# Graph layers on one core: edge pairs processed once, with segment sums read from rings

**Profiler page.** The page is one execution under the profiler, slowest core; times in us unless marked ns, Lnnn a source line. Parts: engine busy times, 40 slices in busy tenths (PEclk is TensorE's granted clock), DMA queues, the critical chain, the costliest instruction groups (busy, mean ns, idle before and its releaser), DMA issues. The chain is left out here.

```text
span 4404.2 us, 98580 instructions
## 1 busy us (share of the span) xinstructions
PE 3817.0 (87%) x19982; PEld 3213.7 (73%) x19983; DVE 3007.7 (68%) x9989; ACT 1603.3 (36%) x4525; POOL 2615.3 (59%) x2791
## 2 busy tenths in 40 slices
PE   5999999989999999885777777754999999999995
PEld 4777777777777777674666666642999999999995
DVE  4444444456565565686777877776788888888888
ACT  0000000020000000384555555556555555555554
POOL 5777777737777777402777777721544544444543
PEclk7999999999999999996999999987999999999997
DMA  7888888827777777402443343311666666666663
GB/s 205 237 233 238 235 235 236 234 80 235 233 234 228 231 232 230 121 1 60 107 106 106 106 106 106 106 33 55 179 172 172 172 172 172 172 172 172 172 172 96
DMA packets 457429, 722.58 MB, mean 164 GB/s; under 512 B 76597, under 2 KB 347837, under 8 KB 457285
## 3 DMA queue, kind: packets, MB, share of 16 engines
q0 software_dynamic: 149696, 437.90, 37.1%
q1 hardware_dynamic: 259781, 239.79, 17.9%
q10 hardware_dynamic: 47808, 43.54, 2.8%
HBM read 664.35 MB, written 56.57 MB: 164 GB/s over the span
## 5 line engine op out<-in xcount | busy, mean ns | idle before, releaser
L357 POOL DMA_INDIRECT l_rows<-p_table,l_idx x664 | 629.8, 949 | 644.9 <-ACT l_idx L348 540.6
L348 ACT ACTIVATE l_idx<-src_t 128x2 int32 (+1 forms) x1341 | 264.3, 198 | 1524.3 <-DVE l_msg L703 772.8
L357 POOL DMA_INDIRECT l_rows<-x_table,l_idx x672 | 637.0, 948 | 271.3 <-issue 173.0
L357 POOL DMA_INDIRECT l_rows<-h_table,l_idx x664 | 643.4, 969 | 216.6 <-issue 172.5
L357 POOL DMA_INDIRECT l_rows<-in_x,l_idx x664 | 629.2, 948 | 219.5 <-issue 190.1
L364 DVE TENSOR_SCALAR l_hot<-iota,rel_t 128x128 f32<-128x128 f32 (+1 forms) x2672 | 678.6, 303 | 60.9 <-issue 53.1
L372 DVE TENSOR_TENSOR agg<-agg,l_seg 128x257 f32 (+1 forms) x1332 | 553.6, 416 | 173.3 <-issue 134.2
L1715 PE MATMUL l_p_core<-w,l_hidT 128*128 128x256 f32 x2656 | 626.6, 378 | 0.0
L1200 PE MATMUL l_seg<-l_rows,l_hot 128*128 128x257 f32 x1344 | 389.5, 416 | 201.3 <-DVE agg L372 182.8
L1715 PEld LDWEIGHTS l_p_core<-w,l_hidT 128*128 128x128 f32 x2656 | 502.1, 189 | 66.7
L459 PE MATMUL l_prod<-we,l_attr 128*128 128x256 f32 x1992 | 486.0, 380 | 4.9 <-DMA l_attr<-in_ea 4.9
(11 more groups left out here) (324 smaller groups left out, 7653.0 us busy)
## 6 DMA issues: line engine op xcount, KB each, us to landing
l_attr<-in_ea SPq DMA_DIRECT2D x664, 192.0 KB
l_attr<-in_ea SPq DMA_DIRECT2D x666, 64.0 KB
e_table<-l_made ACTq DMA_DIRECT2D x332, 128.0 KB
l_made<-e_table SPq DMA_DIRECT2D x332, 128.0 KB
l_rows<-x_table,l_idx POOLq DMA_INDIRECT x672, 2.8
l_rows<-in_x,l_idx POOLq DMA_INDIRECT x664
l_rows<-h_table,l_idx POOLq DMA_INDIRECT x664
l_rows<-p_table,l_idx POOLq DMA_INDIRECT x664
```

The source lines that it names most:

```text
L348: nc.scalar.activation(idx[:, j, :], table_cols(k.src_t, u), ACT.Copy).then_inc(idx_set, 1)
L357: nc.gpsimd.indirect_dma_start(rows[:, j, e, :], None, table, bass.IndirectOffsetOnAxis(idx[:, j, e:e + 1], 0)).then_inc(gathered[j], 16)
```

**Timings so far.**

| | before |
|---|---|
| median of 3 runs | 4408.58 us (4406.5 to 4416.78) |
| profiled execution, own time | 4406.01 us |
| its span | 4404.2 us |
| TensorE busy | 3817.0 us (87%) |
| VectorE busy | 3007.7 us (68%) |
| GpSimd busy | 2615.3 us (59%) |
| ScalarE busy | 1603.3 us (36%) |
| DMA | 722.58 MB, mean 164 GB/s |

**Reference program.**

```python
# mean
aggr = segment_sum(x[src], dst) / maximum(counts, 1)
out = aggr @ W_l.T + x @ W_r.T + b_r
# spline
e = edge_attr_384 @ W_edge.T + b_edge
h = x @ W_node.T + b_node
agg = segment_sum(e * h[src], dst)          # then silu and B-splines of agg
# ball
agg = segment_sum(logmap(x[src], x[dst]) * edge_weight[:, None], dst)   # then node work
# gate
ei = concatenate([x[src], edge_attr_64], -1)
core = maximum(ei @ W1 + b1, 0) @ W2 + b2
agg = segment_sum(sigmoid(ei @ Wg + bg) * core, dst)
```

**Change tried.** The mean, spline and gate stages gather and multiply each of the 313 pairs once, and the results are kept in rings: gathered rows of 32 pairs (mean), messages of 32 pairs (spline), and the high and low parts of messages of 24 pairs (gate). TensorE sums step s from ring entry p = s - window(s), whose place it computes in registers. Masks, segment sums and additions are still made for 332 steps; the last 19 come after the last pair. The setup stage is gone: its tables by pair are built at the start of the mean stage. `rel_t` is written step by step by ScalarE in the mean stage, `src_t` and `ew_t` (for the ball stage) in the spline stage. The weights are loaded between the attribute loads of the mean stage, one at every sixth pair. Loops are unrolled further (32 pairs on TensorE in mean, 24 in gate).

```diff
-PAIRS = NG + W - 1
+STEPS = NG + W - 1
+RING = 32
+GRING = 24
+BEHIND = W
+class Slots:                       # a word holds the ring places of 4 steps
+    def __call__(self, u, j):
+        place = 0 if isinstance(u, int) else j % SLOTS
+        if place == 0:
+            self.word = self.eng.value_load(self.k.slot_row[0:1, bass.DynSlice(u - self.lag, 1)], ...)
+        return self.eng.snap((self.word >> (SLOT * place)) & (2 ** SLOT - 1)).with_bounds(...)
+def pair_of(eng, s, w):
+    p = (w * -1) + s if isinstance(s, int) else s - w
+    return eng.snap(p).with_bounds(min_val=0, max_val=LAST)
+def ring_slot(eng, p):
+    return eng.snap(p & (RING - 1)).with_bounds(min_val=0, max_val=RING - 1)
...
 def edges_mean(nc, k, sb, ps, sem):
             def _(sp):
-                for u, i, j in pairs(sp, slots=S):
+                load_tiles(raw[:, 0, :, :], k.src, src_in)
...
+                weights, n = weight_loads(k, sp, loaded), 0
+                for u in range(NG):
                     wait(sp, multiplied, u + 1 - S)
-                    t = sp.value_load(k.tile_row[0:1, bass.DynSlice(u * G, 1)], min_val=0, max_val=T - G)
-                    sp.dma_start(attr[:, j, :, :], k.ea1[bass.DynSlice(t, 1), :, :, :]...
+                    sp.dma_start(attr[:, u % S, :, :], k.ea1[u * G, :, :, :]).then_inc(attr_in[u % S], 16)
+                    if u >= S and u % 6 == 0:
+                        for _ in weights:
+                            n += 1
+                            break
             def _(pool):
-                for u, i, j in pairs(pool, slots=S):
-                    gather_pair(nc, pool, u, j, idx, idx_set, issued, rows[:, :, :, 0:D], k.x, gathered)
+                for u, i, j in pairs(pool, slots=RING):
+                    if j % BATCH == 0:
+                        indices_ready(pool, idx_set, i * (RING // BATCH) + j // BATCH + 1, issued)
+                    gather_pair(nc, pool, j, idx, rows[:, :, :, 0:D], k.x, gathered)
             def _(act):
+                def relate(s, j):
+                    w = here(s, j)
+                    nc.scalar.activation(table_cols(k.rel_t, s), table_cols(k.dst_p, pair_of(act, s, w)), ACT.Identity, bias=col(k.base, w)).then_inc(rel_in, 1)
             def _(pe):
+                def segment(u, s, j, w):
+                    slot = ring_slot(pe, pair_of(pe, s, w))
...
-                        ... matmul(seg[j % BANKS][:, 0:AW], hot[:, j, e, :], rows[:, j, e, :], ...
+                        ... matmul(seg[j % BANKS][:, 0:AW], hot[:, j, e, :], rows[:, bass.DynSlice(slot, 1), e, :]..., ...
...
+                for s in range(NG - AHEAD, STEPS):
+                    if s < NG:
+                        arrived(s, s // RING, s % RING)
+                    segment(s, s, s % S, here(s + AHEAD, 0))
...
 def edges_spline(nc, k, sb, ps, sem):
-        msg = tmp("l1_msg", [P, R, G, D])
+        msg = tmp("l1_msg", [P, RING, G, D])
+                def by_step(s, j):
+                    p = pair_of(act, s, here(s, j))
+                    nc.scalar.activation(table_cols(k.src_t, s), table_cols(k.src_p, p), ACT.Copy)
+                    nc.scalar.activation(table_cols(k.ew_t, s), table_cols(k.ew_p, p), ACT.Copy)
...
 def edges_gate(nc, k, sb, ps, sem):
-        high = tmp("l3_high", [P, 2, G, D], FP32R)
-        low = tmp("l3_low", [P, 2, G, D], FP32R)
+        high = tmp("l3_high", [P, GRING, G, D], FP32R)
+        low = tmp("l3_low", [P, GRING, G, D], FP32R)
...
-                for u, i, j in pairs(pe):
+                for u, i, j in pairs(pe, slots=GRING):
                     hidden(u, i, j)
                     gates(u, j)
                     if reached(u, 1):
                         times_w2(u - 1, (j - 1) % 2)
                     if reached(u, 2):
-                        segment(u - 2, (j - 2) % R)
+                        segment(u - 2, (j - 2) % GRING, chosen(u, j))
+                times_w2(NG - 1, (NG - 1) % 2)
+                for s in range(NG - 2, STEPS):
+                    segment(s, s, chosen(s + 2, 0))
```

More of the change, by code:

```diff
@@ L24 @@
 NG = -(-T // G)
-PAIRS = NG + W - 1
+STEPS = NG + W - 1
 R = 4
+S = 8
+RING = 32
+GRING = 24
+BEHIND = W
+SLOT = 5
+SLOTS = 4
+THIRDS = -(-4096 // GRING)
+assert all(p * THIRDS >> 12 == p // GRING for p in range(NG + 128))
 HB = 8
@@ L32 @@
 RB = NH * HB
[L33 to L36, removed]
+BALL_STEPS = -(-STEPS // RB) * RB
+TC = -(-T // P)
 WORD = 8
+LAST = BALL_STEPS + WORD - W
+COLS = (LAST + 1) * G
+MARKS = -(-BALL_STEPS // P) * P
+AHEAD_BALL = 6
+STEP_COLS = (BALL_STEPS + AHEAD_BALL) * G
 WBITS = (W - 1).bit_length()
-WPAIRS = SP_ // G - WORD + 1
-assert WBITS + WORD - 1 <= 24 and WORD % R == 0 and RB % WORD == 0 and WPAIRS >= BALL_PAIRS
+WORDS = MARKS - WORD + 1
+assert WBITS + WORD - 1 <= 24 and WORD % R == 0 and RB % WORD == 0 and WORDS >= BALL_STEPS
+assert RING & (RING - 1) == 0 and STEPS % R == 0 and GRING >= BEHIND + 4 and GRING % R == 0 and GRING <= 2 ** SLOT
 AW = D + 1
@@ L45, with rounds @@
 NB = 7
-def rounds(eng, n):
-    yield 0
-    with eng.Fori(1, n) as i:
+def rounds(eng, n, static):
+    for i in range(static):
+        yield i
+    with eng.Fori(static, n) as i:
         yield i
@@ L306, in pairs @@
-def pairs(eng, n=PAIRS, slots=R):
-    for i in rounds(eng, n // slots):
+    for first in range(0, W - 1, 5):
+        last = min(first + 5, W - 1)
+        eng.dma_start(k.xs[:, first:last, 0:D], k.x[first * P:last * P, :].rearrange("(w p) f -> p w f", p=P)).then_inc(loaded, 16)
+        yield
+    eng.dma_start(k.xs[0:TAIL, W - 1, 0:D], k.x[(W - 1) * P:N, :]).then_inc(loaded, 16)
+    yield
+    for dst, src in weights:
+        eng.dma_start(dst[:, :, :], src.rearrange("(c p) o -> p c o", p=P)).then_inc(loaded, 16)
+        yield
@@ new lines, in weight_loads @@
+    for kk in range(NB):
+        eng.dma_start(k.wsp[:, kk, :, :], k.spline_t[kk].rearrange("(c p) o -> p c o", p=P)).then_inc(loaded, 16)
+        yield
+    for half in range(2):
+        for cols, src in ((slice(0, D), k.w1), (slice(D, 2 * D), k.wg)):
+            eng.dma_start(k.we3[half * DE3:(half + 1) * DE3, cols], src[D:D + DE3, :]).then_inc(loaded, 16)
+            yield
+    for dst, src in biases:
+        eng.dma_start(dst, src[None, :].broadcast_to([P, D])).then_inc(loaded, 16)
+        yield
@@ L309, in pairs @@
+def pairs(eng, n=NG, slots=R, static=1):
+    for i in rounds(eng, n // slots, static):
         for j in range(slots):
@@ L381, in edges_mean @@
     LAG = 3
+    BATCH = 4
+    EARLY = RING // BATCH
+    STATIC = EARLY // (S // BATCH)
+    QT = -(-(NG - 1) // P)
+    TP = (NG - 1) // QT
+    assert TP * QT == NG - 1
     ctx = ExitStack()
     with ctx:
[L384 to L387 removed]
@@ L388, in edges_mean, with tmp @@
-        made = ctx.enter_context(nc.sbuf_tensor("l0_made", [P, MADE, D], FP32))
+        def tmp(name, shape, dt=FP32):
+            return ctx.enter_context(nc.sbuf_tensor(name, shape, dt))
+        rows = tmp("l0_rows", [P, RING, G, AW])
+        hot = tmp("l0_hot", [P, S, G, P])
+        idx = tmp("l0_idx", [P, RING, G], I32)
+        attr = tmp("l0_attr", [P, S, KC1, P])
+        made = tmp("l0_made", [P, MADE, D])
+        last_dst = tmp("last_dst", [TP, QT, 16], I32)
+        last_win = tmp("last_win", [TP, QT], I32)
@@ new lines, in edges_mean @@
+        last_pos = tmp("last_pos", [TP, QT])
+        tile_id = tmp("tile_id", [TP, QT])
+        step_row = tmp("step_row", [P, MARKS])
+        passed = tmp("passed", [TP, QT, MARKS])
+        part = tmp("part", [P, 1])
+        base_i = tmp("base_i", [P, W])
+        win_f = tmp("win_f", [1, MARKS])
+        word_f = tmp("word_f", [1, WORDS])
+        moves = tmp("moves", [1, MARKS - 1])
+        near_f = made[0:1, 0:2, :].rearrange("p s f -> p (s f)")[:, 0:MARKS]
+        near_i = made[0:1, 2:4, :].rearrange("p s f -> p (s f)")[:, 0:MARKS].bitcast(I32)
@@ L401, in edges_mean, with by_tile @@
+        full = T // P * P
+        rest = T - full
+        def by_tile(a):
+            return a.rearrange("(t e) -> t e", e=P)
         with nc.Block() as block:
@@ L427, in _ @@
+                for b in range(EARLY):
+                    indices(b)
+                act.wait_ge(win_in, 1)
+                act.wait_ge(tables_in, 1)
+                for u, i, j in pairs(act, slots=S, static=STATIC):
+                    relate(u, j)
+                    if j % BATCH == 1 and reached(u, EARLY * BATCH - BATCH):
+                        indices(i * (S // BATCH) + 1 + j // BATCH)
                     if reached(u, S - 1):
                         store(u - S + 1, (j + 1) % S)
-                for u in range(PAIRS - S + 1, PAIRS):
-                    store(u, u % S)
+                for s in range(NG, STEPS):
+                    relate(s, s % S)
+                    if s - S + 1 < NG:
+                        store(s - S + 1, (s + 1) % S)
@@ new lines, in _ @@
+                V.memset(rows[:, :, :, D:AW], 1.0).then_inc(ones_set, 1)
+                V.memset(k.ones[:, :], 1.0)
```

(170 more changed lines are left out.)

408 lines of the change are left out of this document (153 added, 255 removed).

**Predicted.** It took GpSimd's issue of gathers to bound the first two edge stages and TensorE the gate stage; 20 + 38 + 21 + 45 - 12 = 112 us saved gave 4297 us, 8 times in 10 between 4255 and 4340 us.

**Outcome.** Run time went down by 2.6%.

The kernel after takes 4295.1 us (median of 4 runs, 4291.38 to 4299.28) against 4410.61 us before (4 runs). The ratio is 0.9737, with a 95% interval of 0.972 to 0.9754: 115.5 us less, where 112 us were forecast. The terms of the sum did not come out one by one, though. The table splits the two profiled executions at events of the timeline: the first instruction of the node work behind the mean and spline edges, the first gather of the spline stage, the first matmul and the last addition of the gate stage. By this split the gate edges of the kernel before run from 3084.0 to 4360.8 us, somewhat longer than the list of stages above says.

What follows compares the result with a forecast made beforehand.

Steps and rivals of the forecast that it cites:

- The first two stages are bound by gathers at 2.50 and 2.54 us a pair, so 19 pairs less are worth 47 and 48 us.: Mean and spline edges: GpSimd's issue of gathers sets the pace; 20 and 21 us are left after the tails.
- Each stage gets a tail of 19 steps at 1.4 us, 27 us.: Mean, spline and gate ends: VectorE's masks and addition take 1.0 us a step, 1.4 us with a window read.
- The overlapped setup gives back 38 of 43 us, with a first gather at 16 us.: Start of mean edges: gathers need only transposed sources, and the ring of 32 pairs lets GpSimd keep its lead.
- A register read costs 0.66 us, three quarters of the reads in the gate stage hide, 12 us are lost.: TensorE, gate stage: 78 words read, 51 us if all exposed; queued matmuls hide three quarters, so 12 us are lost.
- The gate stage gains 45 us less those 12.: Gate edges, TensorE full at 3.81 us a pair: 19 pairs worth 72 us, 45 after the tail, less 12 for reads.
- Ball stage and node work keep their time.: Ball stage keeps its 336 steps and its time; forecast change 0 us there and in the node work.

**Why the time came out as forecast, and its parts did not.**

The main cause of the 115.5 us is GpSimd's issue of gathers, above all in the mean stage. A gather costs it 0.95 us there and a pause of 0.30 us, and the chain of issues runs without a break from the first gather to the last. The change makes this chain 38 gathers shorter (47.2 us) and starts it at 10.5 us instead of 61.3 us (50.8 us); the 19 steps that now come after the last pair take 25.2 us back. So the stage ends 72.8 us earlier, out of the 110.6 us by which the two profiles differ. Putting the 38 gathers back, with all else left as changed, made the stage 48.2 us longer; putting back the 19 products that TensorE had been spared made it 1.2 us longer; holding the first gather back by 16.7 us made it end 16.4 us later.

Point by point:

- *The first two stages are bound by gathers at 2.50 and 2.54 us a pair, so 19 pairs less are worth 47 and 48 us.* Right in the mean stage, where the gather phase shrank by 47.2 us and the runs show the cause. In the spline stage it shrank by 51.9 us between the two profiles and the stage took 25.7 us less, but this is read from the traces alone, and its size is partly luck: six kernels with the same spline code took 834 to 840 us there instead of 825.3 us, so that only 11 to 17 us of the 851.0 us before are saved. What moved was the time of an issue, 963 ns on average in the kernel after and 977 to 985 ns in the six, with pauses of 0.30 us in all; why is open.
- *Each stage gets a tail of 19 steps at 1.4 us, 27 us.* Right, as a size: what follows the last pair's own work grew by 25.2, 26.2 and 25.9 us in the mean, spline and gate stages. The price was put on VectorE; in the mean stage's tail VectorE waits 0.48 us in every step for TensorE's segment sums, one every 1.3 us.
- *The overlapped setup gives back 38 of 43 us, with a first gather at 16 us.* The mechanism was right, its size too small: the first gather went out at 10.5 us, against 61.3 us before, and all of the 50.8 us came back.
- *A register read costs 0.66 us, three quarters of the reads in the gate stage hide, 12 us are lost.* That some of it hides was right: with ring places taken from the program instead of registers the loop took 8.0 us less. The 0.66 us were misread, as a mean that takes in the start of the ball stage: 17 of the 51 waits, all before 2100 us, made up 21.8 of the 33.5 us, and the others cost 0.34 us each. The run without registers removed the reads and the computing of places together, so it prices both. The tail also fell, from 30.9 to 23.4 us. In the tail the granted clock was higher too, 0.93 in place of 0.54, so how much of the 7.5 us is reads and how much is clock stays open.
- *The gate stage gains 45 us less those 12.* This is the step that failed: it gained 16.1 us. At the old pace 19 pairs less should have made its loop 72 us shorter; it became 42.0 us shorter. The loop's body of 24 pairs was not priced. At each turn of the loop VectorE stood idle for 2.76 to 3.40 us, and the step that crossed the turn took some 2.1 us more. With VectorE alone put back into a loop of four pairs the stage took 1244.3 us instead of 1260.8 us, and with the register work left out as well 1225.3 us. The Trainium skill's page "Runtime: NRT & Kernel Launch", section "Instruction fetch mechanics", says that a taken branch whose target is not in the two pages that the instruction memory then holds must wait until the target's page is fetched, and states a larger instruction memory for TensorE than for most engines. The trace fits this: VectorE's queue stood for 3.2 us right behind its branch, TensorE's own pause at the turn was 0.24 us, and with the short loop no pause of VectorE without a releaser was longer than 0.3 us. The fetch itself was not observed; what the runs show is that the length of VectorE's loop decides.
- *Ball stage and node work keep their time.* Nearly: spline nodes and ball together took 3.5 us more, not explained.

So the forecast of 4297 us was close in part by luck, because errors cancelled: 15 us too little in the mean stage and 5 us in the spline stage stand against 17 us too much in the gate stage and some 4 us elsewhere.

**What to carry to other kernels.**

Find the engine whose chain of issues never pauses, and count what a change takes off that chain and how early it lets the chain start; the matmuls saved beside it were worth 1.2 us here. When a ring forces a longer loop body, price the turn of the loop on each engine by itself: an engine that is busy 80% of the time can still stop the one that is full. Work moved to the end of a stage should be priced as a chain, step by step, since there is nothing left there to hide it.

**What the runs showed that was not expected.**

- VectorE's turn of a loop of 24 pairs cost 2.9 us of idle time on average, ten times in 1000 us, while ScalarE went on 0.2 us after its branch at the turn of a loop of 24 pairs; in a loop of four pairs VectorE's longest pause without a releaser was 0.3 us.
- GpSimd's pace in the mean stage did not move with the load on the queues: 1.25 us a gather at 236 GB/s before, and the same at 338 GB/s from 40 to 60 us of the kernel after. In the spline stage it did move, from run to run: an issue took 963 to 985 ns on average there, instead of 948 ns.
- In the gate stage's tail the granted clock was 0.54 after TensorE had waited 2.21 and 1.78 us for the last pairs, that is, mostly the level of 1.2 GHz; the same segment sums with places from the program kept 0.93, after waits of 2.30 and 1.58 us. Windows of the kernel after, and of the kernel with places from the program:

```profile
4220.00:4250.00 30.00, 25.08 (x84) 19.10 (x84) 17.79 (x63) 0.63 (x1) 0.00 (x0) 0.54 0.00 1
```

```profile
4222.00:4246.00 24.00, 17.43 (x93) 13.68 (x91) 18.59 (x64) 1.50 (x3) 0.00 (x0) 0.93 0.00 0
```
